# Resampling step with a third slot for its high and low window parts, and the next image's group statistics one step later

**Profile.** One profiled execution on the slowest core, in us unless ns is written; L12 is line 12 of the kernel. 1 busy time (PEld: TensorE's weight loads), 2 busy tenths in 40 slices (PEclk: granted clock), 3 DMA queues, 4 the chain that ended last, 5 costly groups with the idle time before them and its releaser, 6 DMA issues.

```text
span 521.1 us, 7764 instructions; the slowest of 8 cores (512.9 to 521.1 us)
## 1 busy us (share of the span) xinstructions
PE 477.0 (92%) x2655; PEld 410.5 (79%) x2655; DVE 327.6 (63%) x732; ACT 221.9 (43%) x396; POOL 192.2 (37%) x320
## 2 busy tenths in 40 slices
PE   0199999899999998989999999899999999999996
PEld 0175799788588887878889999799588887899995
DVE  4682448895552367887776648986631346857774
ACT  0140543463440044447775545364331034657673
POOL 7420016462071037956582006453052014623320
PEclk9988999999999998789999999999999999979998
DMA  8741694000100139546784200000110027458642
GB/s 190 232 122 63 190 337 111 1 0 24 48 14 19 68 86 279 160 123 184 209 257 120 81 2 1 0 2 24 32 30 5 0 52 224 119 147 216 178 128 81
DMA packets 41145, 54.20 MB, mean 104 GB/s; under 512 B 9537, under 2 KB 27741, under 8 KB 41107
## 3 DMA queue, kind: packets, MB, share of 16 engines
q1 hardware_dynamic: 29891, 34.14, 22.4%
q0 software_dynamic: 6016, 11.09, 8.8%
q10 hardware_dynamic: 5200, 8.48, 5.3%
HBM read 40.29 MB, written 11.72 MB: 100 GB/s over the span
## 4 chain that ended last, share of the span: by engine, by line
PE 73%; DVE 12%; DMA 4%; POOL 4%; issue 3%; ACT 3%; SPq 0%; DVEq 0%; POOLq 0%; ACTq 0%
PE psum L1685 70%; DVE reg_f_r L1564 2%; PE psum L1877 2%; POOL reg_y L786 1%; DVE reg_y L1396 1%; DMA xin<-in_x 1%; DMA reg_a<-grid_scratch 1%; ACT reg_f_r L905 1%; DVE reg_y L1421 1%; DVE qmax L1420 1%; DVE reg_a L1412 1%; DMA reg_y<-agent_scratch 1%; DVE reg_y L1599 1%; DMA agent_scratch<-reg_m 1%; POOL reg_m L757 1%
## 5 line engine op out<-in xcount | busy, mean ns | idle before, releaser
L491 POOL DMA_DIRECT2D reg_a<-grid_scratch x94 | 56.3, 604 | 124.3 <-DMA grid_scratch<-reg_a 63.5
L1564 DVE TENSOR_TENSOR reg_f_r<-reg_a,reg_f_r 117x512 fp32r<-117x512 f32 x90 | 64.7, 718 | 40.9 <-ACT reg_f_r L905 40.7
L1110 ACT ACTIVATE reg_y<-psum 128x512 f32<-128x512 f32 x90 | 53.6, 596 | 64.2 <-PE psum L1685 64.2
L1685 PEld LDWEIGHTS psum<-op_dn,reg_y 128*128 128x128 f32 x512 | 71.1, 202 | 6.7 <-DVE reg_y L1599 0.9
L1685 PE MATMUL psum<-op_dn,reg_y 128*128 128x117 f32 (+5 forms) x512 | 70.5, 282 | 0.0
L1685 PE MATMUL psum<-reg_f_r,op_up 119*128 119x512 f32 x192 | 64.1, 444 | 5.7 <-DVE reg_f_r L1564 5.6
L905 ACT ACTIVATE reg_f_r<-reg_a 117x512 fp32r<-117x512 f32 x90 | 56.2, 624 | 9.4 <-DMA reg_a<-grid_scratch 7.2
L1685 PE MATMUL psum<-reg_a_r,reg_f_r 128*128 128x392 f32 x192 | 49.9, 341 | 0.0
L1685 PE MATMUL psum<-w_2T_hl_r,reg_y_r 128*128 128x512 f32 x128 | 44.3, 399 | 0.0
L1599 DVE TENSOR_SCALAR reg_y<-reg_y 128x512 f32<-128x512 f32 x90 | 42.4, 472 | 2.7 <-ACT reg_y L1110 2.6
L1685 PEld LDWEIGHTS psum<-reg_f_r,op_up 119*128 119x128 f32 x192 | 33.7, 202 | 12.3 <-DVE reg_f_r L1564 7.7
(11 more groups left out here) (209 smaller groups left out, 1018.2 us busy)
## 6 DMA issues: line engine op xcount, KB each, us to landing
reg_a<-grid_scratch POOLq DMA_DIRECT2D x68, 117.0 KB, 3.9
reg_a<-grid_scratch SPq DMA_DIRECT2D x60, 117.0 KB
xin<-in_x SPq DMA_DIRECT2D x8, 512.0 KB, 7.0
grid_scratch<-reg_a SPq DMA_DIRECT2D x32, 128.0 KB, 2.8
out<-x SPq DMA_DIRECT2D x16, 256.0 KB
reg_a<-grid_scratch POOLq DMA_DIRECT2D x26, 110.0 KB, 3.3
reg_a<-grid_scratch SPq DMA_DIRECT2D x26, 110.0 KB
reg_a<-in_x_turned SPq DMA_DIRECT2D x2, 1024.0 KB, 11.4
```

The costliest lines, as they stand in the source:

```text
L491: eng.dma_start(raw[0:rows * cols_, g % RAW, CELL * j:CELL * j + CELL], bass.AP(tensor=grid_dram.tensor, offset=cell(pair, k0, l0), ap=ste ...
L1110: act.activation(ypt[:, s % RING, :], psum[:, 6 + s % 2, :], ACT.Prelu, alpha=SLOPE).then_inc(leaky_ready, 1)
L1564: dve.tensor_tensor(win_lo[0:WIN_N, s % 2, :], raw[0:WIN_N, (STEPS * b + s) % RAW, :], win_hi[0:WIN_N, s % 2, :].bitcast(F32), ALU.subtrac ...
L1685: return pe.matmul(out_, lhsT, rhs, start=start, stop=stop, **kw)
```

**Starting point.**

- time, median of 3 runs: 521.93 us (521.85 to 524.05)
- the profiled execution's own time: 522.87 us
- its span on the slowest core (core 0): 521.1 us
- spans of cores 0 to 7: 521.1, 518.2, 515.5, 512.9, 513.7, 515.3, 513.9, 515.4 us
- mean granted PE clock of cores 0 to 7: 0.970, 0.974, 0.981, 0.983, 0.981, 0.977, 0.982, 0.981
- busy on core 0: PE, PEld, DVE, ACT, POOL: 477.0, 410.5, 327.6, 221.9, 192.2 us
- share of the chain that ended last: PE, DVE, DMA, POOL, ACT: 73%, 12%, 4%, 4%, 3%

**Computes.**

```python
def reference(x, ...):                       # x: (16, 512, 32, 32), float32
    x = x + _L0_conv_ref(_gn(x), 32, 32, ...)   # layer 0: agent attention with pooled 7x7 agents, projection, two dense layers
    x = x + _L1_conv_ref(_gn(x), L1_conv_bias, L1_conv_up_filter, L1_conv_down_filter)
    return x

def _L1_conv_ref(x, bias, up_filter, down_filter):
    y = _upfirdn2d_sep(x, up_filter, UP, 1, PADDING, float(UP * UP))   # twice as many rows and columns, 12 taps
    y = y + bias[None, :, None, None]
    y = jnp.where(y >= 0, y, y * SLOPE) * GAIN
    y = jnp.clip(y, -CLAMP, CLAMP)
    y = _upfirdn2d_sep(y, down_filter, 1, DOWN, (0, 0, 0, 0), 1.0)     # back to 32x32
    return y

def _gn(v, G=32, eps=1e-5): ...              # group norm over 16 channels and all positions
```

**Patch.**

- The high and the low part each get a third slot. Slots 0 and 1 stay where they were; slot 2 lies in the part of `reg_a` that held `h1_tmp`, a buffer of the dense layer ahead of the steps.
- The copy (`win_copy`) and the subtraction (`win_rest`) run three steps ahead of their `up` instead of two. In front of the steps there are three of each instead of two; the copy for step s+3 waits for `up(s)`.
- The two bias rows of each slot are loaded by six transfers instead of two, and these now wait until the dense layer's low parts (`h1_low`) are done, since slot 2 lies over their scratch.
- The next image's group statistics (`STAT_AT`, a small matmul on PE) and its group norm on DVE (`NORM_AT`) move from steps 9 and 10 to steps 10 and 11.

```diff
--- before.py
+++ after.py
@@ -126,6 +126,7 @@
 RING = 4
 
 RAW = 7
+SLOTS = 3
 
 
 LAST_BN_AT, STAT1_AT, NORM1_AT, X2N_AT, X2N_POOL_AT, TURN1_AT = 1, 2, 3, (9, 10), 7, 11
@@ -149,7 +150,7 @@
 RSQRT_PARTS = 12
 NORM_PARTS, NORM_GAPS = RSQRT_PARTS + 4, 3
 BN_AT = (5, 6, 7, 8)
-STAT_AT, NORM_AT, XN_AT = 9, 10, range(18, 34, 2)
+STAT_AT, NORM_AT, XN_AT = 10, 11, range(18, 34, 2)
 COLS_AT = {12: (0, 1), 13: (2, 3), 14: (4, 5), 15: (6,)}
 POOLED_AT, MIX_AT, CONV_AT, PW_AT, TURN_AT = 16, 19, 24, 34, 42
 NEXT_ROWS_AT = {0: (0, 1), 4: (2, 3)}
@@ -235,7 +236,8 @@
 
 
         _, reg_f = overlay("reg_f", [P, RING, C])
-        win_hi, win_lo = reg_f[:, 0:2], reg_f[:, 2:4]
+        win_hi = [reg_f[:, 0], reg_f[:, 1]]
+        win_lo = [reg_f[:, 2], reg_f[:, 3]]
         f_all_hi = reg_f
         f_hi = f_all_hi[0:PAIR]
 
@@ -277,6 +279,8 @@
         left = part(left_at, C, of=reg_a_r)
         m_tmp = part(LOW, C)[0:PAIR]
         h1_tmp = part(LOW, 2, HALF)
+        win_hi.append(part(LOW, C, of=reg_a_r))
+        win_lo.append(part(LOW + C, C, of=reg_a_r))
 
 
         x2n = part(left_at + C, 2, N)
@@ -627,11 +631,13 @@
 
                 sp.wait_ge(h1_made, 8 * b + 8)
                 move_left(m_hi, m_lo, m_left)
-                for half, win in enumerate((win_hi, win_lo)):
-
-                    sp.dma_start(win[WIN_N:WIN_N + 2].bitcast(F32).rearrange("p k (j c) -> p (k j) c", j=2),
-                                 bass.AP(tensor=bias_dram.tensor, offset=C * half, ap=[[2 * P, 2], [0, RING], [1, 2 * P]]))\
-                        .then_inc(bias_load, 16)
+                sp.wait_ge(h1_low, 8 * b + 8)
+                for half, wins in enumerate((win_hi, win_lo)):
+
+                    for win in wins:
+                        sp.dma_start(win[WIN_N:WIN_N + 2].bitcast(F32).rearrange("p (j c) -> p j c", j=2),
+                                     bass.AP(tensor=bias_dram.tensor, offset=C * half, ap=[[2 * P, 2], [0, 2], [1, 2 * P]]))\
+                            .then_inc(bias_load, 16)
                 if ahead:
                     load_x(b + 1, (0, 1))
                 store_block(b, 0, 0)
@@ -1094,9 +1100,9 @@
                     if loads_of(g, False):
                         act.wait_ge(raw_load[g % RAW], 16 * loads_of(g, False))
                     act.wait_ge(raw_load_pool[g % RAW], 16 * loads_of(g, True))
-                    if s >= 2:
-                        act.wait_ge(up_made, g - 1)
-                    copy(win_hi[0:WIN_N, s % 2, :], raw[0:WIN_N, g % RAW, :]).then_inc(win_high, 1)
+                    if s >= SLOTS:
+                        act.wait_ge(up_made, g - SLOTS + 1)
+                    copy(win_hi[s % SLOTS][0:WIN_N], raw[0:WIN_N, g % RAW, :]).then_inc(win_high, 1)
 
                 act.wait_ge(norm1_ready, 2 * b + 1)
                 for half in range(2):
@@ -1109,12 +1115,12 @@
                     act.wait_ge(up_made, STEPS * b + s + 1)
                     act.activation(ypt[:, s % RING, :], psum[:, 6 + s % 2, :], ACT.Prelu, alpha=SLOPE).then_inc(leaky_ready, 1)
 
-                win_copy(0)
-                win_copy(1)
+                for s in range(SLOTS):
+                    win_copy(s)
                 leaky(0)
                 for s in range(STEPS):
-                    if s + 2 < STEPS:
-                        win_copy(s + 2)
+                    if s + SLOTS < STEPS:
+                        win_copy(s + SLOTS)
                     if s + 1 < STEPS:
                         leaky(s + 1)
                     if TURN1_AT <= s < TURN1_AT + BLOCKS:
@@ -1561,13 +1567,13 @@
                 def win_rest(s):
 
                     dve.wait_ge(win_high, STEPS * b + s + 1)
-                    dve.tensor_tensor(win_lo[0:WIN_N, s % 2, :], raw[0:WIN_N, (STEPS * b + s) % RAW, :],
-                                      win_hi[0:WIN_N, s % 2, :].bitcast(F32), ALU.subtract).then_inc(win_low, 1)
+                    dve.tensor_tensor(win_lo[s % SLOTS][0:WIN_N], raw[0:WIN_N, (STEPS * b + s) % RAW, :],
+                                      win_hi[s % SLOTS][0:WIN_N].bitcast(F32), ALU.subtract).then_inc(win_low, 1)
 
                 for i in range(NT):
                     if i == NT - 1:
-                        win_rest(0)
-                        win_rest(1)
+                        for s in range(SLOTS):
+                            win_rest(s)
                     if ahead and i in (5, 6):
 
                         dve.wait_ge(x_loaded[i - 5], 16 * (b + 2))
@@ -1630,8 +1636,8 @@
                             dve.wait_ge(turn_made, 2 * BLOCKS * b + BLOCKS)
                         x2_norm(3, X2N_AT.index(s))
                     norm_part(s, 0)
-                    if s + 2 < STEPS:
-                        win_rest(s + 2)
+                    if s + SLOTS < STEPS:
+                        win_rest(s + SLOTS)
                     norm_part(s, 1)
                     clamp(s)
                     norm_part(s, 2)
@@ -2006,7 +2012,7 @@
                         first, n = 2 * P * pairs.index(pair), 2 * P * pairs.count(pair)
                         cs = slice(first, first + n)
                         high, low = [op_up[:, pair, half] if wide else strip_up[:, half, pair] for half in range(2)]
-                        ins = mm3(psum[:, 6 + s % 2, cs], high, low, win_hi[rows, s % 2, cs], win_lo[rows, s % 2, cs], True, True)
+                        ins = mm3(psum[:, 6 + s % 2, cs], high, low, win_hi[s % SLOTS][rows, cs], win_lo[s % SLOTS][rows, cs], True, True)
                     ins.then_inc(up_made, 1)
 
                 def down(s):
@@ -2037,7 +2043,7 @@
                         if last:
                             ins.then_inc(z_made, 1)
 
-                pe.wait_ge(bias_load, 32 * (b + 1))
+                pe.wait_ge(bias_load, 16 * 2 * SLOTS * (b + 1))
                 pe.wait_ge(strip_load, 48 * (b + 1))
                 up(0)
```

**Predicted.** PE sets the pace, busy 477.0 of 521.1 us. Gains of 3 us (subtraction waits) and 1 us (statistics), less 1 us for late windows, make 3 us; with 0.5 us from the clock, 518.4 us, within 514.5 to 523.0 us.

**After the run.** Run time went up by 1.4%.

The changed kernel took 528.66 us (median of 5 runs, 527.48 to 532.59) against 521.93 us before (median of 5 runs, 520.28 to 524.05). The ratio is 1.014, 95% interval 1.0102 to 1.0178: slower by about 7 us. The profiled execution took 532.59 us, with a span of 530.9 us on its slowest core, core 4; the spans of cores 0 to 7 are 517.5, 519.2, 521.0, 525.0, 530.9, 521.6, 525.9 and 518.2 us.

A forecast was written before the change was run, and what follows sets the result against it.

The forecast's parts named there:

- The kernel is bound by PE: Whole kernel: PE busy 477.0 of 521.1 us; where the change acts it waits little, always for DVE, 6.5 us for subtractions.
- the wait for the clamp: Where DVE is full (5.90 of 6 us): this wait replaces the subtraction's, so only 3 of 6.5 us count as recovered.
- the price of a late window: At the dense layer's last addition, behind the third copy and subtraction: about 0.5 us lost per image, 1 us together.
- The prediction's way to the other side: Dense layer: late third window delays leaky function and last addition some 2 us per image; about 525 us; slower's chance 0.13.
- A gain of 0.5 us from the clock: Stretch at the lower clock after the first steps: fewer PE waits may spare part of it, counted as 0.5 us.
- The later statistics give back 1 us: First image's step 9: moving the statistics later recovers most of PE's 1.20 us idle time, say 1 us.
- the two waits for the statistics: Where the change acts: PE waits for the statistics once in each half of the program; 1.20 us at step 9.

**Why the prediction was wrong.**

It forecast 518.4 us; 528.66 us were measured, outside its range of 514.5 to 523.0 us.

- *The kernel is bound by PE, which waits only for DVE's subtraction where the change acts, and these waits go.* They went: 5.5 to 7.6 us of them on each core before, practically none after. The forecast that the wait for the clamp (which follows the subtraction in VectorE's list) takes the place of part of them, 3 of 6.5 us being kept as gain, was right in kind and wrong in size: after, PE waited 6.6 to 10.7 us for the clamp.
- *The step that failed: the price of a late window was looked for only at the head of the steps.* The prediction's way to the other side, a late third window holding up the leaky function, was the right mechanism, but it was placed ahead of step 0, at about 0.5 us for each image. Steps 0 to 9 became shorter there, 21.0 to 20.1 us. For the steps themselves the sum had only gains, since each subtraction is done a step before `up` needs it; it had no term for what a copy a step further ahead holds up when its window is late. That term was 7.8 us in steps 32 to 37 of the first image.
- **The main cause.** While GpSimd computes the next image's agents it issues one window every 3.5 to 3.8 us, against a step of 1.6 to 1.9 us, so the windows arrive late whatever the copies do: the copy for step 35 started 3.1 us after the leaky function of step 32 before, and 2.4 us after it in the changed kernel (medians of the cores). Three steps ahead instead of two, the in-order list of ACT has the copy for step 35 ahead of the leaky function of step 33 instead of 34, and DVE's has the subtraction for step 35 ahead of the clamp of step 32 instead of 33: the same late window stops work that is due one step sooner. On core 4 the down products of steps 32 and 33 waited 1.37 and 1.65 us for such clamps. Steps 32 to 37 grew from 12.2 to 20.0 us, more than the whole loss of about 7 us.
- *How the runs show it.* With the statistics put back to their old step and the slots and the lead of three kept, the ratio was 1.0110 and these steps took 20.7 us. With the three slots kept and only the lead put back to two steps they took 12.5 us and the kernel's ratio fell from 1.014 to 1.0051 (1.0005 to 1.0097; two of its six executions were still at 528.10 and 529.59 us, and what those lost was not traced). With the three-step lead kept, GpSimd's windows of steps 33 to 37 issued from SyncE's queue and the next image's turned input loaded eight steps later, the windows came in time, and steps 32 to 37 took 11.6 us. That last kernel was still slow (1.0127): its steps 37 to 44 took 18.5 us (11.5 in the changed kernel). On core 4 SyncE's queue, standing in a round trip through DRAM, was late with a later window there and cost PE a wait of 4.1 us by the same mechanism.
- The Trainium skill's page "PSUM — Partial Sum Buffer", section "Engine vs sequencer instructions", states that ScalarE's, VectorE's and GpSimdE's queues are strict FIFO. The trace agrees on core 4: the leaky function of step 33 started at 271.41 us, 0.54 us after the late copy ahead of it, though its own matmuls had started at 267.75 us and that copy's data was not due before step 35.
- *A gain of 0.5 us from the clock.* It was the other way round in steps 32 to 37. Waits of 2.6 us in steps 32 to 35 left core 0 at the full clock, and steps 32 to 37 took 14.7 us; waits of 2.7 us were followed by 13.7 us at 1.2 GHz on core 6, and they took 21.0 us. By these cores' lengths the waits are worth an estimated 2.5 us of the 7.8 us (14.7 less 12.2), and the fallen clock, on five of eight cores, the rest. The metric is the time of the slowest core, and in the profiled execution that was one of the five.
- The page "TensorE: Matmul & The Clock Gate" of the Trainium skill, section "Part 1: The HAM clock gate (the "warmup" mystery)", says that the gate is set by how busy PE has been recently. The trace agrees on core 4: PE was busy for 6.27 of 10.00 us, and the next 10.40 us were at a granted clock of 0.52, PE busy all through.
- *The later statistics give back 1 us.* They gave nothing back, and may cost a little: alone in the kernel before they gave a ratio of 1.0030 (1.0000 to 1.0061), and the first image's steps 0 to 44 took 94.6 us instead of 92.7. Their wait of 1.18 us went over into that for the subtraction (1.18 + 0.82 us became 2.36 us), as DVE is full there; another 1.0 us was lost in steps 37 to 44, whose cause was not traced. The prediction also placed the two waits for the statistics, 4.3 us, one in each half of the program. On core 0 they ended at 15.1 and 225.2 us, and the first, of 3.1 us, lies outside the steps; only the second, of 1.20 us, could be gained, as the sum had it.
- *What held:* where nothing is late, a step more of lead does gain: 0.9 us in steps 0 to 9 and 0.8 us in steps 18 to 32 of the first image, and 0.6 us in the second image's first 18 steps. The sum is 2.3 us, where 3 us were counted for these waits; what was missing were the losses.
- Of the profiled execution's span, some 3 us more than before had passed when the steps began (199.3 against 196.1 us, medians of the cores). The kernel with the statistics alone, which changes nothing ahead of the steps, had 198.6 us there, so this is not put down to the change.

**What to carry to other kernels.**

A deeper buffer is two things: room, and a consumer that runs further ahead. In an in-order engine the second moves a wait for input ahead of work that has all it needs; before raising a lead, look in every stage for the slowest producer of that input, here a queue that issues between computations, and compare its interval with the step (3.7 against 1.8 us). Room without lead cost nothing that these runs can tell from the other edit's share. And a few microseconds of scattered waits on PE can cost about three times their length where the clock falls behind them: 2.7 us of waits on core 6 went with steps that were 8.8 us longer than the 12.2 us before.

**What the runs showed of the hardware that was not expected.**

Nearly the same total of waits gave two lengths on cores of one run. Core 0 and core 6 of the changed kernel waited 2.6 and 2.7 us for the clamp about steps 32 to 35, with 1.4 and 2.1 us as the longest; core 0 kept 2.4 GHz, core 6 was then granted 1.2 GHz for 13.7 us, and the five steps took 14.7 and 21.0 us. The windows of 117 KB for steps 35 and 36 on core 4 were copied 5.0 us after their issue, about a stretch with a DMA share of 0.81; the median time from issue to landing was 3.9 us before and 4.1 us after.
